# Local transformer feed-forward: half of the features moved by DMA, normalisation one group ahead, gated values in two places

### What does this kernel compute?

```
def shift_token(t):                       # second half of the features comes from the token before
    t1, t2 = jnp.split(t, 2, axis=-1)
    t2 = jnp.pad(t2, ((0, 0), (1, 0), (0, 0)))[:, :-1]
    return jnp.concatenate([t1, t2], axis=-1)
...
    x = x + o @ wo                        # end of the attention half of the layer
    h = shift_token(x)
    mu = h.mean(-1, keepdims=True)
    var = h.var(-1, keepdims=True)
    h = (h - mu) / jnp.sqrt(var + 1e-05) * lg + lb
    h = h @ w1 + b1                       # 128 -> 682
    a, g = jnp.split(h, 2, axis=-1)
    h = a * jax.nn.gelu(g, approximate=False)
    x = x + h @ w2 + b2                   # 341 -> 128
```

### What was edited?

The shift on TensorE is gone. SyncE moves the second half of the features of each group one partition on by two DMAs, into a ring of three tiles (`older`), and VectorE centres from two places: the first half from A, the second from `older`, by two reductions, an addition and two fused multiply-adds. VectorE normalises group 0 ahead of the last `residual` of the attention (`f_first`), and each next group between the gatings of the group two steps behind. The order of the stages and their lags are new on all four engines. The gated values of odd groups go to the attention's tiles `prob` and `pT`, those of even groups to `hid` as before, and fT lies in the attention's tile `raw`. The table of gelu is loaded behind the first square.

```diff
@@ local_transformer: tiles and semaphores
-        fT = sb("fT", [P, 4 * P])
+        fT = raw[:, 0:4 * P]
+        older = sb("older", [P, RING, 4, 64])
+        halves = sb("halves", [P, 2, 4])
...
+        def hidden(m, c):
+            return (prob[:, c, :, :].rearrange("p c k -> p (c k)") if c < 2 else pT[:, 0, :]) if m % 2 else hid[:, c, :]
@@ SyncE, behind the loads of each layer
+            def shift_half(l, g):
+                m = l * NG + g
+                sp.wait_ge(a_sb, l * NT + 4 * g + 4)
+                sp.wait_ge(fcen, max(0, m - RING + 1))
+                sp.dma_start(older[0:1, m % RING, :, :], A[P - 1:P, 4 * g:4 * g + 4, 64:P]).then_inc(moved[m % RING], 16)
+                sp.dma_start(older[1:P, m % RING, :, :], A[0:P - 1, 8 + 4 * g:12 + 4 * g, 64:P])\
+                    .then_inc(moved[m % RING], 16)
...
+                sp.wait_ge(zeroed, N_ZERO)
+                for g in range(NG):
+                    shift_half(l, g)
@@ GpSimd
-                pipeline(NG, [(rsqrt, 0), (add_b2, 1)])
+                pipeline(NG, [(add_b2, 3), (rsqrt, 0)])
@@ TensorE
-                pe.wait_ge(a_sb, (l + 1) * NT)
                 pe.wait_ge(ffn_w, 16 * N_FFN_W * (l + 1))
-                def f_shift(g):
-                    m = l * NG + g
-                    pe.wait_ge(fcen, m)
-                    out = ps[:, F_H, :].rearrange("p (t d) -> p t d", d=P)
-                    pe.matmul(out[:, :, 0:64], ident[:, :], tokens(A, 4 * g + 8, 4, 0), start=True, stop=True)
-                    pe.matmul(out[:, :, 64:128], shift[:, :], tokens(A, 4 * g + 8, 4, 1), start=True, stop=False)
-                    pe.matmul(out[:, :, 64:128], carry[:, :], tokens(A, 4 * g, 4, 1), start=False, stop=True)\
-                        .then_inc(fh_ps, 1)
...
                     for t in range(4):
                         for c, (at, size) in enumerate(HC):
-                            mm = pe.matmul(ps[:, F_Y, P * t:P * t + P], hid[0:size, c, P * t:P * t + P],
+                            mm = pe.matmul(ps[:, F_Y, P * t:P * t + P], hidden(m, c)[0:size, P * t:P * t + P],
                                            w2[0:size, c, :], start=(c == 0), stop=(c == 2))
-                pipeline(NG, [(f_shift, 0), (f_turn, 1), (f_down, 2), (f_up, 1)])
+                pipeline(NG, [(f_turn, 0), (f_down, 2), (f_up, 0)])
@@ ScalarE
-                act.preload_act_table_set("gelu_and_others")
-                act.wait_ge(ffn_w, 16 * N_FFN_W * (l + 1))
                 def f_square(g):
                     m = l * NG + g
+                    act.wait_ge(summed, (l + 1) * NT)
                     act.wait_ge(fcen, m + 1)
...
-                pipeline(NG, [(f_copy, 1), (f_square, 0), (f_gelu, 1)])
+                f_square(0)
+                act.preload_act_table_set("gelu_and_others")
+                act.wait_ge(ffn_w, 16 * N_FFN_W * (l + 1))
+                pipeline(NG, [(f_gelu_0, 2), (f_gelu_1, 2), (f_square_next, 0), (f_gelu_2, 2), (f_copy, 1)])
@@ VectorE
                 def f_centre(g):
                     m = l * NG + g
-                    dve.wait_ge(fh_ps, m + 1)
-                    dve.tensor_reduce(mean[:, :], rows4, AX, ALU.add).then_inc(fmean, 1)
+                    parts = (A[:, 8 + 4 * g:12 + 4 * g, 0:64], older[:, m % RING, :, :])
+                    dve.wait_ge(a_sb, l * NT + 4 * g + 4)
+                    dve.wait_ge(moved[m % RING], 32 * (m // RING + 1))
+                    dve.wait_ge(fcen, m)
+                    for h in range(2):
+                        dve.tensor_reduce(halves[:, h, :], parts[h], AX, ALU.add).then_inc(fsummed, 1)
+                    dve.wait_ge(fsummed, 2 * m + 2)
+                    dve.tensor_tensor(mean[:, :], halves[:, 0, :], halves[:, 1, :], ALU.add).then_inc(fmean, 1)
                     dve.wait_ge(fmean, m + 1)
-                    dve.tensor_scalar(mean[:, :], mean[:, :], 1.0 / P, None, ALU.mult).then_inc(fscaled, 1)
-                    dve.wait_ge(fscaled, m + 1)
                     dve.wait_ge(fhn, m)
-                    dve.tensor_tensor(cen[:, :, :], rows4, mean[:, :].unsqueeze(2).to_broadcast([P, 4, P]),
-                                      ALU.subtract).then_inc(fcen, 1)
+                    for h in range(2):
+                        op = dve.scalar_tensor_tensor(out=cen[:, :, 64 * h:64 * h + 64],
+                                                      in0=mean[:, :].unsqueeze(2).to_broadcast([P, 4, 64]),
+                                                      scalar=-1.0 / P, in1=parts[h], op0=ALU.mult, op1=ALU.add)
+                    op.then_inc(fcen, 1)
...
                         dve.wait_ge(gelu_sb, 3 * m + c + 1)
-                        dve.wait_ge(fy_ps, m)
-                        dve.scalar_tensor_tensor(out=hid[0:size, c, :], in0=ps[0:size, F_A + c % 2, :],
+                        dve.wait_ge(fy_ps, max(0, m - 1))
+                        dve.scalar_tensor_tensor(out=hidden(m, c)[0:size, :], in0=ps[0:size, F_A + c % 2, :],
...
-                pipeline(NG, [(f_centre, 0), (f_result, 2), (f_gate_0, 1), (f_variance, 0), (f_gate_1, 1),
-                                   (f_scale, 0), (f_gate_2, 1)])
+                def f_first(n):
+                    if n == NT - 1:
+                        f_centre(0)
+                        f_variance(0)
+                        f_scale(0)
...
+                pipeline(NT, [(f_first, 4), (residual, 4), (unit_length, 2), (cosines, 1), (divide, 3), (copy_k, 2),
+                              (norm_squares, 1), (softmax_shift_0, 2), (softmax_shift_1, 2)])
+                dve.wait_ge(ffn_w, 16 * N_FFN_W * (l + 1))
+                pipeline(NG, [(f_gate_0, 2), (f_centre_next, 0), (f_gate_1, 2), (f_variance_next, 0), (f_result, 3),
+                              (f_gate_2, 2), (f_scale_next, 0)])
```

More of the change, by code:

```diff
@@ L39 @@
 LAYERS = 2
+RING = 3
 HID = 341
@@ L530, in local_transformer @@
         T_H, T_QK, T_V, T_S, T_O = 0, 1, 3, 4, 6
-        F_H, F_T, F_A, F_G, F_Y = 0, 1, 2, 4, 6
+        F_T, F_A, F_G, F_Y = 1, 2, 4, 6
+        moved = [sem(f"moved{n}") for n in range(RING)]
+        def hidden(m, c):
+            return (prob[:, c, :, :].rearrange("p c k -> p (c k)") if c < 2 else pT[:, 0, :]) if m % 2 else hid[:, c, :]
         zeroed, turn_in, const_in, const16 = sem("zeroed"), sem("turn_in"), sem("const_in"), sem("const16")
@@ L545, in local_transformer @@
         oT_ps, oT_sb, wo_ps, a_sb = sem("oT_ps"), sem("oT_sb"), sem("wo_ps"), sem("a_sb")
-        fh_ps, fmean, fscaled, fcen, fsqd, fvar, feps, frstd, fhn, fT_ps, fT_sb = (
-            sem("fh_ps"), sem("fmean"), sem("fscaled"), sem("fcen"), sem("fsqd"), sem("fvar"), sem("feps"),
+        fsummed, fmean, fcen, fsqd, fvar, feps, frstd, fhn, fT_ps, fT_sb = (
+            sem("fsummed"), sem("fmean"), sem("fcen"), sem("fsqd"), sem("fvar"), sem("feps"),
             sem("frstd"), sem("fhn"), sem("fT_ps"), sem("fT_sb"))
@@ L645, in _ @@
                 pe.wait_ge(y_sb, l * NG)
-                def tokens(src, n, count, half):
-                    return src[:, ds(n, count), 64 * half:64 * half + 64]
                 def shift_h(n):
@@ L790, in f_up @@
                         for bank, col in ((F_A, at), (F_G, HID + at)):
-                            mm = pe.matmul(ps[0:size, bank + c % 2, :], w1[:, col:col + size], fT[:, :],
+                            mm = pe.matmul(ps[0:size, bank + c % 2, :], w1[:, col:col + size], fT,
                                            start=True, stop=True)
@@ L919, in f_copy, with f_gelu @@
                     act.wait_ge(fa_ps, 3 * m)
-                    act.activation(fT[:, :], ps[:, F_T, :], ACT.Identity, bias=lb[:, :], scale=lg[:, :])\
+                    act.activation(fT, ps[:, F_T, :], ACT.Identity, bias=lb[:, :], scale=lg[:, :])\
                         .then_inc(fT_sb, 1)
-                def f_gelu(g):
+                def f_gelu(g, c):
                     m = l * NG + g
-                    for c, (at, size) in enumerate(HC):
+                    for at, size in HC[c:c + 1]:
                         act.wait_ge(fa_ps, 3 * m + c + 1)
@@ L929, in f_gelu, with f_gelu_0, f_gelu_1, f_gelu_2 @@
                                        bias=b1g[0:size, c:c + 1]).then_inc(gelu_sb, 1)
-                pipeline(NG, [(f_copy, 1), (f_square, 0), (f_gelu, 1)])
+                def f_gelu_0(g):
+                    f_gelu(g, 0)
+                def f_gelu_1(g):
+                    f_gelu(g, 1)
+                def f_gelu_2(g):
+                    f_gelu(g, 2)
+                def f_square_next(g):
+                    if g:
+                        f_square(g)
+                f_square(0)
+                act.preload_act_table_set("gelu_and_others")
+                act.wait_ge(ffn_w, 16 * N_FFN_W * (l + 1))
+                pipeline(NG, [(f_gelu_0, 2), (f_gelu_1, 2), (f_square_next, 0), (f_gelu_2, 2), (f_copy, 1)])
         @block.vector
@@ L1070, in f_result, with f_centre_next, f_variance_next, f_scale_next @@
```

(15 more changed lines are left out.)

### What did one profiled run look like?

The page is one execution under the profiler, slowest core; times in us unless marked ns, Lnnn a source line. Parts: engine busy times, 40 slices in busy tenths (PEclk is TensorE's granted clock), DMA queues, the critical chain, the costliest instruction groups (busy, mean ns, idle before and its releaser), DMA issues. The chain is left out here.

```text
span 1659.0 us, 35800 instructions
## 1 busy us (share of the span) xinstructions
PE 1272.5 (77%) x11786; PEld 912.6 (55%) x11786; DVE 1112.0 (67%) x2688; ACT 969.0 (58%) x2343; POOL 728.2 (44%) x760
## 2 busy tenths in 40 slices
PE   5888875999999979799999997953222577778890
PEld 3666653666666645466666664531011466667880
DVE  3677664888888756588888874647876776684043
ACT  3666654788788633578887873325444556654340
POOL 4667666455445312444554541221122214541755
PEclk9899897999999999999999999986555779898995
DMA  2000002000000010000000000020030324325751
GB/s 61 2 2 2 2 2 64 2 2 2 2 2 2 1 30 1 15 2 2 2 2 2 2 2 1 1 66 8 26 96 25 104 67 144 114 88 169 215 170 51
DMA packets 58810, 64.31 MB, mean 39 GB/s; under 512 B 9885, under 2 KB 38663, under 8 KB 58631
## 3 DMA queue, kind: packets, MB, share of 16 engines
q1 hardware_dynamic: 54535, 53.63, 11.0%
q0 software_dynamic: 4096, 8.40, 1.6%
HBM read 46.10 MB, written 15.93 MB: 37 GB/s over the span
## 5 line engine op out<-in xcount | busy, mean ns | idle before, releaser
L612 POOL TENSOR_TENSOR lt_t_sin<-lt_raw,lt_rot 128x512 f32<-128x512 f32 x128 | 160.9, 1278 | 293.9 <-ACT lt_raw L824 277.1
L1699 ACT ACTIVATE re_add<-re_link 128x8 f32<-128x8 f32 x512 | 111.3, 217 | 164.8 <-DVE re_link L1893 159.7
L1893 DVE TENSOR_TENSOR_SCAN re_link<-re_mul,re_add 128x24 f32<-128x24 f32 x512 | 107.2, 209 | 75.5 <-ACT re_add L1699 43.9
L621 POOL TENSOR_TENSOR lt_t_cos<-lt_t_cos,lt_t_sin 128x1024 f32<-128x1024 f32 x64 | 151.7, 2370 | 9.2
L1497 PE MATMUL ps<-re_xgT,re_ring 128*128 128x128 f32 x736 | 114.8, 307 | 37.2 <-ACT re_xgT L1680 21.5
L852 ACT ACTIVATE lt_prob<-lt_prob 128x512 f32<-128x512 f32 x128 | 80.6, 630 | 100.4 <-DVE lt_prob L988 100.4
L670 PE MATMUL ps<-lt_wqkv,lt_hT 128*128 128x512 f32 x256 | 124.4, 609 | 9.0 <-ACT lt_hT L817 5.7
L1497 PEld LDWEIGHTS ps<-re_xgT,re_ring 128*128 128x128 f32 x736 | 102.7, 216 | 49.1 <-issue 48.8
L985 DVE TENSOR_REDUCE lt_mx<-ps 128x4 f32<-128x512 f32 x128 | 87.8, 686 | 40.6 <-PE ps L710 40.6
L1895 DVE TENSOR_TENSOR re_add<-re_link,re_z 128x8 f32<-128x8 f32 x512 | 96.0, 187 | 18.1 <-DVE re_link L1893 0.5
L1509 PE MATMUL ps<-Y,re_hid 128*128 x736 | 105.0, 291 | 1.3 <-ACT re_hid L1686 1.3
(11 more groups left out here) (278 smaller groups left out, 3445.4 us busy)
## 6 DMA issues: line engine op xcount, KB each, us to landing
re_ring<-re_pack_hbm SPq DMA_DIRECT2D x92, 256.0 KB
re_res_hbm<-re_res SPq DMA_DIRECT2D x20, 256.0 KB, 3.4
re_pack_hbm<-re_late SPq DMA_DIRECT2D x1, 2032.0 KB
X<-L_attn_x_dram SPq DMA_DIRECT2D x3, 512.0 KB, 3.9
lt_wqkv<-L_ffn_wqkv_dram SPq DMA_DIRECT2D x2, 768.0 KB, 4.8
out_dram<-X SPq DMA_DIRECT2D x3, 512.0 KB, 3.8
re_xg_hbm<-re_xg SPq DMA_DIRECT2D x1, 1472.0 KB, 13.2
re_ring<-L_ffn_W_dram SPq DMA_DIRECT2D x1, 1024.0 KB, 5.6
```

Of the source, the lines that this page charges most:

```text
L612: pool.tensor_tensor(t[:, :, :, to], u[:, :, :, frm], r[:, :, to].unsqueeze(2).to_broadcast([P, 2, LH, half]), ALU.mult)\
L621: pool.tensor_tensor(t, t, t_sin[:, :], ALU.add).then_inc(roped, 1)
L1699: act.activation(add[:, i % 2, t + 1, :, H_], link[:, i % 2, t, :, A_], ACT.Tanh).then_inc(h_sb, 1)
L1893: dve.tensor_tensor_scan(row[0], row[1], row[2], 0.0, ALU.mult, ALU.add).then_inc(linked, 1)
```

### How long did it take before?

| | us |
|---|---|
| median of 3 runs | 1662.95 (1662.35 to 1673.25) |
| profiled execution, its own time | 1660.75 |
| its span in the trace | 1659.0 |
| layer 0: last tile of A begins to be written | 588.71 |
| layer 0: first reduction of the normalisation of group 0 begins | 590.72 |
| layer 0: scaled rows of group 0 done | 595.95 |
| layer 0: up-projection of group 0 begins | 597.53 |
| layer 0: up-projection of group 7 begins | 672.15 |
| layer 0: last group of Y written | 682.77 |
| busy, of the 25 us from 625 to 650: TensorE, VectorE, ScalarE, GpSimd | 23.45, 16.51, 8.16, 5.44 |

### What happened to the run time?

The edit saved 0.81% of the run time.

The changed kernel took 1649.14 us (median of 7 runs, 1646.71 to 1655.41), the kernel before 1662.35 us (7 runs, 1660.35 to 1673.25): a ratio of 0.9919, 95% interval 0.9894 to 0.9944, so 13 us faster. The profiled executions took 1660.75 and 1650.63 us, each within 1.6 us of its median, with spans of 1659.0 and 1648.9: the traces show 10.1 us of the 13.

The account below looks back on a forecast made before the run. TensorE was taken to set the feed-forward's pace. Head 2.2, first period 2.7 and six periods 2.0, less tail 2.7, gave about 4.2 us a layer, 8 us for both: 1655 us, range 1645 to 1663.

Parts of the forecast that it names:

- the new wait of the steady groups: Feed-forward groups: TensorE stands between down-projection and next up-projection through result (0.69 us) and third gating (0.74 us).
- the earlier head: Before the first up-projection: group 0's normalisation starts at 585.95 instead of 590.72, first up-projection 2.2 us earlier.
- the longer tail: End of the feed-forward: result, gating, down-projection and result run in series, 2.7 us more.
- first period: First to second up-projection: no down-projection to wait for, about 7.9 us, 2.7 us less.
- taking both layers alike: Both layers' feed-forwards: each gains about 4.2 us, 8 us for both.
- The steady period: Six feed-forward periods: each falls by 0.35 us to 10.3 us, 2 us in all.
- The moves by DMA: DMA shift of the feature halves: has more than a period to land, so costs nothing.
- The prediction's way to a slower kernel: VectorE's centring: stretched by GpSimd, holds back gatings, adds 1.5 us to each of 16 groups: 1679 us.

### Why the kernel became 13 us faster, and what the prediction had right and wrong

The kernel went from 1662.35 to 1649.14 us. The prediction was 1655 us, 8 us faster. It had the new wait of the steady groups, the earlier head and the longer tail right; its first period and its taking both layers alike failed, and the gain came out too small by 5 us.

**The main cause.** The kernel became faster because TensorE no longer does the shift and because group 0 is normalised earlier, but most of what the change took off TensorE in the steady groups came back as a new wait. TensorE lost 1.3 us of shift (1.45 with its drain) and a wait of 0.5 us in every group, but each period fell only from 10.65 to 10.11 us, because VectorE's new order puts the result of the group before ahead of the third gating, and TensorE's next up-projection waits for that gating: 1.53 us per group. That this order is what holds the period up is shown. With the gating and the result exchanged, and nothing else, the period was 8.35 us, TensorE was busy in all of the 35 us looked at, and the kernel took 1628.3 us, 21 us less than the changed one. The gain that was left is, by the traces, 4.9 us in layer 0 and 7.1 in layer 1. In the two layers together it is 6.4 us in the six steady periods, and at the ends of the loop 6.4 in the head (from the last division of the attention to the first up-projection) and 4.5 in the first period, less 5.3 in the tail (from the eighth up-projection to the last Y): about half of it in the steady periods and half at the ends.

**The head (predicted 2.2 us a layer, measured 2.95 and 3.43).** The prediction let VectorE normalise group 0 in the time in which it used to wait for the last projection of the attention, and put ScalarE's copy of group 0 behind the square of group 1. Both are in the trace. The size was off: the first up-projection was put 10.0 us behind the start of the last division and came 9.3 behind it. The prediction gives no terms for this stretch, so which of them was too long stays open. With the normalisation put back behind the residual the kernel took 1657.3 us, 8 us more, and the first up-projection of layer 0 started 2.84 us later: nearly the whole gain of that head comes of the early start.

**The steady period (predicted 10.3 us, measured 10.11).** The prediction let TensorE do up-projection, turn and down-projection in a row and then wait through result and third gating. That chain is right, term by term: up-projection 5.30 for 5.23, down-projection and drain 2.88 for 2.99, result 0.61 and gating with restart 0.88, together 1.49 for 1.43. The term that was mis-sized most is the turn, 0.44 instead of 0.65 us: it follows the up-projection at once, where it used to start behind a wait. That is a gain of 3.2 us a layer over the six periods, where 2.0 was predicted. The moves by DMA cost nothing, as predicted: VectorE shows no wait for one from 615 to 665 us. That the shift's removal brings no gain by itself is shown too. With the DMA shift alone, in the old order, four of the six steady periods of layer 0 stayed at 10.63 to 10.74 us and two took 12.2, the wait for the scaled rows grew from 0.52 to 1.80, and the kernel took 1666.9 us, 0.3% more than before.

**The first period (predicted 7.9 us, measured 9.37 and 9.42).** This is the time from the first up-projection to the second, in which the new order has no down-projection. The step failed: the prediction took every up-projection at 5.2 us. The first took 7.7, because TensorE had been nearly idle from 589 to 595 us and the granted clock stood at 0.53 (the lower level, 1.2 GHz) when it started. The rest of the period took 1.8 us (602.62 to 604.43), where 2.7 were left for it. With products thrown away in that stretch the clock stayed at 1.00, the up-projection took 5.50 us, the first period 7.36, and each layer took 2.0 us less. The Trainium skill, "TensorE: Matmul & The Clock Gate", Part 1 (the clock gate), describes a clock at half rate after idleness and at full rate after sustained work. The trace of the changed kernel agrees, with 0.52 and 0.53 in those stretches and 1.00 behind them. What decides it in a given stretch these traces don't settle: in layer 0 of the kernel before the clock stayed at 1.00, though TensorE was busy only 2.83 of the 7.5 us ahead of its first up-projection.

**Both layers alike (predicted 4.2 us for each).** This step failed as well; measured were 4.9 and 7.1. In layer 1 the kernel before already had the slow first up-projection (clock 0.50, first period 12.53 us against 10.74 in layer 0), so the change lost nothing there that had not been lost, and gained 3.1 us in that period where layer 0 gained 1.4. The rows that were read all came from layer 0, and a granted clock of 0.80 in the head of layer 1, known beforehand, was not used. The two misses nearly cancelled, by luck: the first periods gained 4.5 us together where 5.4 was predicted. There is one trace of the kernel before, so how often its layers differ in this way is not known.

**The tail (predicted 2.7 us more, measured 2.63)** was right. The attention of layer 1 was taken as unchanged, and took 1.6 us longer in the trace: the clock stood at 0.72 from 684 to 690 us, where it was 1.00 before. The longer tail alone doesn't bring this: with the thrown-away products in the head the tail was 13.25 us too, the clock behind it stayed at 1.00, and that attention took 318.7 us, as in the kernel before. What does is open.

**What was feared.** The prediction's way to a slower kernel was that GpSimd stretches the new centring on VectorE. It did not happen: the two multiply-adds took 424 and 418 ns (at most 426) over all 16 groups, as GpSimd's addition runs at another time. That addition does meet the scaling product, which takes 1.71 us beside it and 0.69 alone, as it did before. The Trainium skill, "GPSIMD Engine Reference", section "Specifications", says that VectorE instructions with two SBUF inputs contend with GpSimd for the SBUF interface; the durations of 1.71 and 0.69 us agree. It costs nothing here: the product ends at 656.47 us, and the turn that needs it starts at 660.30, behind the up-projection and without a wait.

Open: the times differ by 13.2 us and the two traces by 10.1. The profiled execution of the kernel before lies 1.6 us below its median, that of the changed kernel 1.5 above, and together that is the missing 3.1; what varies from one execution to the next isn't attributed. Nor is the difference outside the feed-forwards, which the prediction took as none: by the traces the feed-forwards gained 12.0 us, and 1.9 were lost elsewhere, 1.6 of them in the attention of layer 1.

### What carries over to other kernels?

Work taken off the busiest engine shortens a loop only as far as its next wait ends earlier; before the work is removed, write down for each stage what it waits for in the new order, and look for an operation that nobody waits for soon (here the result) queued ahead of one that the busiest engine needs next (here the third gating). One exchanged pair in VectorE's list was worth more (21 us) than all the rest of the change (13 us). Look at every instance of a stage, not at one: the two layers ran the same code and gained 4.9 and 7.1 us.

### What did the runs show of the hardware that was not expected?

- With the DMA shift alone, in the old order, TensorE waited 1.80 us in each period of 10.6 us, and the granted clock fell behind that wait in two of six steady groups of layer 0 and one of six of layer 1 (the down-projection took 4.51 to 4.58 us instead of 2.94). In the changed kernel, with waits of 1.53 us in periods of 10.11 us, it was 1.00 from 620 to 661 us. So a TensorE kept waiting can cost more than the wait; no run varied the wait alone.
- Six products a layer whose results nobody reads, 5.5 us of TensorE time in idle stretches, brought 2.0 us a layer, because the up-projection behind them ran at 1.00 instead of about 0.53.
- Ahead of the local transformer the code was the same in all kernels, and yet the first load behind it was issued at 255.4 to 256.9 us in four profiles and at 251.1 and 251.2 us in the two others. A difference of a few us between two profiles has to be located before it is given to an edit.
